# A two-layer residual RNN on one core: GpSimd works through each chunk of 16 steps in four equal parts, not in parts of 12 and 4

## The chip, the cores and the metric

The kernel runs on one core of one Trainium2 chip. The metric is the device time of one execution in microseconds; the median of several runs is compared. Besides the runs, one execution was recorded by the profiler, and all rows shown come from that.

## The reference

Two recurrent layers, one on top of the other, each with a residual connection. Batch 2, 2048 time steps, 512 features, all in float32:

```
def layer(x, h0, Wx, Wh, b):
    xW = einsum('ntd,dh->nth', x, Wx) + b
    def step(prev_h, xw):
        next_h = tanh(prev_h @ Wh + xw)
        return next_h, next_h
    _, h = scan(step, h0, swapaxes(xW, 0, 1))
    return swapaxes(h, 0, 1)

x = x + layer(x, cond_1024, L0_cond_Wx, L0_cond_Wh, L0_cond_b)
x = x + layer(x, cond_1024, L1_cond_Wx, L1_cond_Wh, L1_cond_b)
```

Layer 1's input at a time step is x plus layer 0's state at that step. The 2048 steps of a layer can only be done one after the other.

## The kernel before

Features lie on the 128 partitions, in M = 4 blocks. float32 operands of matmuls are split into two fp16 parts, a high one (rounded) and a low one (the rest). Time is cut into C = 128 chunks of U = 16 steps. X, the whole input, stays in SBUF, and states are added to it in place until it is the output.

Five engines run programs of their own, written in this order by hand and joined by semaphores:

- **TensorE** (`pe`): the main loop makes 127 passes, c = 1 to 127. A pass first projects layer 0's input of chunk c (`project(0)`) and layer 1's of chunk c-1 (`project(1)`): a bias matmul (L381) and 32 matmuls (L387) each. Then it does 16 times a recurrent step of layer 0 and one of layer 1, of 32 small matmuls each (L405), in two halves of the output features. A step waits for the state of the same layer's previous step, half by half (`h_ready`). Layer 0 runs one chunk ahead, so while one layer's state is being made, TensorE works for the other.
- **VectorE** (`dve`): for each step two reductions (L358), which sum the terms of the pre-activation out of PSUM, one for each half, and two state splits (L365): low half of the new state = fp32 state less its high half. `h_ready` follows from them.
- **ScalarE** (`act`): for each half two tanhs, to fp16 (L274, the high half of the state) and to fp32 into `h_chunk` (L276), then `tanh_done`. Ahead of the first step of a part it waits with `h_used` until GpSimd is done with the states that this part of `h_chunk` held in the chunk before (L271).
- **GpSimd** (`pool`): one `turn(c)` for each pass. It splits layer 0's input of the next chunk (`split_x0`, L194 and L196) once `project(0)` is done. Then it makes layer 1's input of chunk c, part by part (`split_x1`): it waits for the tanh of the part's last step, writes the high half of X + state (L208), adds the state to X (L201) and writes the low half (L213). Then, again part by part, it adds layer 1's states of chunk c-1 to X (`add_states`, L201). `project(1)` of the next pass waits for the last part's L213 by the count of `x_ready`, and the stores to the output, which SP issues, for the last `h_used`.
- **SP** (`sp`): loads, and nine stores of finished chunks.

The parts are `PARTS`: steps 0 to 11 and steps 12 to 15. The counts that a wait compares with are worked out from `PARTS` (`used`) or with the number of parts written out (`x_splits`).

Of the kernel before, what the change touches and what calls it, by code (L numbers as in the profile page):

```python
# [5 lines left out]
def residual_rnn_pair(nc, x_t, cond_t, wx0, wh0, b0, wx1, wh1, b1, out_t):  # L6
# [16 lines left out]
    U = 16  # L23
# [6 lines left out]
    NW = 32  # L30
    H = 2
    V = 8
    PARTS = (slice(0, 12), slice(12, U))
    BANK = 512
    GROUP = U * S * B
    MH = M // H
# [15 lines left out]
    with ExitStack() as ctx:  # L52
# [76 lines left out]
        def x_splits(l, c):  # L129


            if isinstance(c, int) and (l, c) == (0, 0):
                return 1
            return 3 * c + (-1, 4)[l]

        def used(c, part):

            return (c + 1) * len(PARTS) + part + 1

# [4 lines left out]
        def _(sp):  # L144
# [22 lines left out]
            for n in STORES:  # L167

                sp.wait_ge(h_used[1], used(c + n - 1, len(PARTS) - 1))
                sp.dma_start(out_t[:, c * CW:(c + n) * CW], X[:, c * CW:(c + n) * CW]).then_inc(stored, 16)  # L170
# [4 lines left out]
        def _(pool):  # L175
# [8 lines left out]
            def chunk(c):  # L184
                return X[:, bass.ds(c * CW, CW)].rearrange("p (m u b) -> p m u b", m=M, u=U)

            def wait_apart(what, value):

                pool.wait_ge(what, value)
                pool.sem_inc(pool_waited, 1)  # L190
# [8 lines left out]
            def add_states(l, c, part):  # L199
                now = PARTS[part]  # L200
                nc.gpsimd.tensor_tensor(chunk(c)[:, :, now, :], chunk(c)[:, :, now, :], h_chunk[l][:, :, now, :],  # L201
                                        ALU.add).then_inc(h_used[l], 1)

            def split_x1(c, part):

                now = PARTS[part]
                wait_apart(tanh_done[0], c * (H * U) + H * now.stop)
                nc.gpsimd.tensor_tensor(x_part[1][:, :, now, HI, :], chunk(c)[:, :, now, :], h_chunk[0][:, :, now, :],  # L208
                                        ALU.add).then_inc(x_hi[1], 1)
                add_states(0, c, part)  # L210
                wait_apart(h_used[0], used(c, part))
                wait_apart(x_hi[1], c * len(PARTS) + part + 1)
                nc.gpsimd.tensor_tensor(x_part[1][:, :, now, LO, :], chunk(c)[:, :, now, :], x_part[1][:, :, now, HI, :],  # L213
                                        ALU.subtract).then_inc(x_ready, 1)

            def turn(c, split0=True, layer0=True, layer1=True):
# [3 lines left out]
                if layer0:  # L220
                    if not isinstance(c, int) or c >= 1:
                        wait_apart(proj_done[1], c)
                    for part in range(len(PARTS)):
                        split_x1(c, part)
# [152 lines left out]
        def _(pe):  # L377
# [36 lines left out]
            pe.wait_ge(b_step, B_STEPS)  # L414
            pe.wait_ge(wx_ready[0], M)
            pe.wait_ge(x_ready, x_splits(0, 0))
            project(0)
            pe.wait_ge(wh_ready[0], M)
# [6 lines left out]
            with nc.Fori(1, C, engines=(mybir.EngineType.PE,)) as c:  # L425
                pe.wait_ge(x_ready, x_splits(0, c))
                pe.wait_ge(sum_ready[0], c * (U * H))
                project(0)
                pe.wait_ge(x_ready, x_splits(1, c - 1))
                pe.wait_ge(sum_ready[1], (c - 1) * (U * H))  # L430
                project(1)
                with nc.Fori(0, U, V, engines=(mybir.EngineType.PE,)) as u:
                    for v in range(V):
                        step(0, c * U + u + v)
                        step(1, (c - 1) * U + u + v)
# [33 lines left out]
```

## Time and profile before

| | |
|---|---|
| runs | median 3681.65 us (3681.63 to 3681.97, three runs) |
| profiled execution | 3676.21 us, span of the instructions 3674.4 us |
| TensorE granted clock | 0.997 of full speed over the span |
| TensorE busy | 3604.5 us, 98% |
| VectorE busy | 2418.1 us, 66% |
| ScalarE busy | 2029.3 us, 55% |
| GpSimd busy | 411.8 us, 11%, 1294 instructions |

Busy time counts each engine's compute instructions; matmuls are pipelined and overlap, so TensorE's 98% says that some matmul was under way, not that a new one started at every moment it could. In the rows, PE is TensorE's matmul, PEld its weight load, DVE VectorE, ACT ScalarE, POOL GpSimd.

### The profile page before, as it was taken

The numbers are of one execution on the slowest core, as the hardware profiler recorded it, in microseconds if no ns is written. First come the engines' busy times: TensorE is split into PE (matmuls) and PEld (weight loads), VectorE is DVE, ScalarE is ACT, GpSimd is POOL, SyncE is SP. The second block draws the span as 40 slices with busy tenths as digits, with TensorE's granted clock in tenths as the row PEclk, the third lists the DMA queues.
The fourth block names the chain that finished last, engine by engine and source line by source line (L and its number), as shares of the span: only waits on it lengthen the run. The fifth ranks groups of instructions, "written<-read, shape, count | busy, mean of one in ns | idle before, by whom it ended". The sixth has DMA issues, their size and how long they took to land.

```text
span 3674.4 us, 339636 instructions
## 1 busy us (share of the span) xinstructions
PE 3604.5 (98%) x139520; PEld 3566.7 (97%) x139520; DVE 2418.1 (66%) x16422; ACT 2029.3 (55%) x16401; POOL 411.8 (11%) x1294
## 2 busy tenths in 40 slices
PE   7999999999999999999999999999999999999998
PEld 7999999999999999999999999999999999999998
DVE  6666666666666666666666666666666666666665
ACT  4555555555555555555555555555555555555554
POOL 1111111111111111111111111111111111111110
PEclk9999999999999999999999999999999999999998
DMA  3000000000000000000000000000000000000000
GB/s 139 0 0 0 0 0 0 0 0 0 23 0 0 0 0 0 0 0 0 0 23 0 0 0 0 0 0 0 0 0 23 0 0 0 0 11 0 6 3 4
DMA packets 3972, 21.26 MB, mean 6 GB/s; under 512 B 472, under 2 KB 1008, under 8 KB 3312
## 3 DMA queue, kind: packets, MB, share of 16 engines
q1 hardware_dynamic: 3952, 20.99, 1.4%
q8 instruction: 13, 0.21, 0.0%
q14 instruction: 7, 0.06, 0.0%
HBM read 12.60 MB, written 8.39 MB: 6 GB/s over the span
## 4 chain that ended last, share of the span: by engine, by line
PE 97%; issue 1%; DVE 1%; ACT 1%; DMA 0%; POOL 0%; SPq 0%; POOLq 0%; ACTq 0%
PE banks L405 90%; PE banks L387 7%; PE banks L381 1%; ACT h_wide L274 0%; DVE h_wide L365 0%; ACT h_chunk L276 0%; DVE z_sum L358 0%; DMA w_f_x<-wx 0%; DVE w_part_h L318 0%; DVE w_part_x L318 0%; DVE b_tmp L306 0%; ACT w_part_x L261 0%; DVE b_part L309 0%; DVE b_rest L311 0%; SPq L148 0%
## 5 line engine op out<-in xcount | busy, mean ns | idle before, releaser
L405 PE MATMUL banks<-h_wide,w_part_h 128*128 128x32 f16 x131072 | 3347.4, 176 | 25.8 <-DVE h_wide L365 17.6
L405 PEld LDWEIGHTS banks<-h_wide,w_part_h 128*128 128x128 f16 x131072 | 3312.5, 96 | 51.0 <-DVE h_wide L365 21.2
L274 ACT ACTIVATE h_wide<-z_sum 128x4 f16<-128x4 f32 x8192 | 1625.6, 199 | 1638.7 <-DVE z_sum L358 1638.7
L365 DVE TENSOR_TENSOR h_wide<-h_chunk,h_wide 128x4 f16<-128x4 f32 x8192 | 1359.0, 167 | 921.8 <-ACT h_chunk L276 813.9
L358 DVE TENSOR_REDUCE z_sum<-banks 128x4 f32<-128x16 f32 x8192 | 1357.9, 171 | 327.6 <-PE banks L405 307.2
L276 ACT ACTIVATE h_chunk<-z_sum 128x4 f32<-128x4 f32 x8192 | 1553.6, 190 | 0.0
L208 POOL TENSOR_TENSOR x_part<-X,h_chunk 128x96 f16<-128x96 f32 (+1 forms) x256 | 81.6, 319 | 3080.4 <-ACT h_chunk L276 3080.4
L387 PE MATMUL banks<-x_part,w_part_x 128*128 128x64 f16 x8192 | 269.8, 194 | 0.0
L387 PEld LDWEIGHTS banks<-x_part,w_part_x 128*128 128x128 f16 x8192 | 261.0, 98 | 0.0
L201 POOL TENSOR_TENSOR X<-X,h_chunk 128x32 f32 (+2 forms) x512 | 158.4, 320 | 32.1 <-ACT h_chunk L276 26.1
L381 PE MATMUL banks<-b_select,b_part 128*128 128x128 f16 x256 | 57.6, 225 | 41.2 <-issue 30.1
L213 POOL TENSOR_TENSOR x_part<-X,x_part 128x32 f16<-128x32 f16 (+3 forms) x256 | 82.3, 322 | 87.4 <-POOL X L201 87.1
L381 PEld LDWEIGHTS banks<-b_select,b_part 128*128 128x128 f16 x256 | 24.7, 97 | 53.7 <-issue 52.1
L196 POOL TENSOR_TENSOR x_part<-X,x_part 128x128 f16<-128x128 f16 (+1 forms) x128 | 58.9, 460 | 23.8 <-PE banks L387 12.8
L194 POOL CAST x_part<-X 128x128 f16 (+1 forms) x128 | 37.5, 293 | 36.0 <-issue 29.6
L318 DVE SCALAR_TENSOR_TENSOR w_part_x<-w_f_x,w_part_x 128x512 f16<-128x512 f32 x8 | 5.6, 718 | 3.5 <-ACT w_part_x L261 3.4
L261 ACT ACTIVATE w_part_x<-w_f_x 128x512 f16<-128x512 f32 x8 | 4.8, 617 | 2.4 <-DMA w_f_x<-wx 2.4
L318 DVE SCALAR_TENSOR_TENSOR w_part_h<-w_f_h,w_part_h 128x512 f16<-128x512 f32 x8 | 5.2, 685 | 0.0
L261 ACT ACTIVATE w_part_h<-w_f_h 128x512 f16<-128x512 f32 x8 | 4.7, 616 | 0.9 <-DMA w_f_h<-wh 0.9
L180 POOL TENSOR_SCALAR_AFFINE_SELECT b_select<-b_select 128x128 f16<-128x128 f16 x3 | 2.2, 730 | 0.5 <-POOL b_select L177 0.2
L261 ACT ACT_TABLE_LOAD x1 | 1.3, 1283 | 0.7 <-PEq L461 0.7
L309 DVE COPY b_part<-b_tmp 4x128 f16<-4x128 f16 x6 | 1.2, 202 | 0.2
(14 smaller groups left out, 5.5 us busy)
## 6 DMA issues: line engine op xcount, KB each, us to landing
X<-x_t SPq DMA_DIRECT2D x1, 8064.0 KB, 27.3
out_t<-X SPq DMA_DIRECT2D x3, 2048.0 KB, 7.6
w_f_x<-wx SPq DMA_DIRECT2D x4, 512.0 KB, 4.5
w_f_h<-wh SPq DMA_DIRECT2D x4, 512.0 KB, 5.5
out_t<-X SPq DMA_DIRECT2D x1, 1024.0 KB, 4.4
out_t<-X SPq DMA_DIRECT2D x1, 512.0 KB, 2.7
out_t<-X SPq DMA_DIRECT2D x1, 256.0 KB, 2.0
X<-x_t SPq DMA_DIRECT2D x1, 128.0 KB, 4.2
```

Of the source, the lines that this page charges most:

```text
L194: nc.gpsimd.tensor_copy(x_part[0][:, :, :, HI, :], chunk(c)).then_inc(x_hi[0], 1)
L196: nc.gpsimd.tensor_tensor(x_part[0][:, :, :, LO, :], chunk(c), x_part[0][:, :, :, HI, :], ALU.subtract).then_inc(x_ready, 1)
L201: nc.gpsimd.tensor_tensor(chunk(c)[:, :, now, :], chunk(c)[:, :, now, :], h_chunk[l][:, :, now, :], ALU.add).then_inc(h_used[l], 1)
L208: nc.gpsimd.tensor_tensor(x_part[1][:, :, now, HI, :], chunk(c)[:, :, now, :], h_chunk[0][:, :, now, :], ALU.add).then_inc(x_hi[1], 1)
L213: nc.gpsimd.tensor_tensor(x_part[1][:, :, now, LO, :], chunk(c)[:, :, now, :], x_part[1][:, :, now, HI, :], ALU.subtract).then_inc(x_ready, 1)
L274: nc.scalar.activation(h_part[l][:, half(h), HI, :], z_sum[l][:, half(h), :], ACT.Tanh, scale=1.0 / WSCALE)
L276: nc.scalar.activation(h_chunk[l][:, half(h), u, :], z_sum[l][:, half(h), :], ACT.Tanh, scale=1.0 / WSCALE).then_inc(tanh_done[l], 1)
L358: nc.vector.tensor_reduce(z_sum[l][:, half(h), :], z_terms(l, h, u), AX.XY, ALU.add).then_inc(sum_ready[l], 1)
L365: nc.vector.tensor_tensor(h_part[l][:, half(h), LO, :], h_chunk[l][:, half(h), u, :], h_part[l][:, half(h), HI, :], ALU.subtract).then_inc ...
L381: last = nc.tensor.matmul(into.rearrange("p (m u s b) -> p m u s b", m=M, u=U, s=S)[:, :, :, HI, :], b_part[l][:, :], b_select[:, :, :, :] ...
L387: last = nc.tensor.matmul(banks[:, xw_at(l, m):xw_at(l, m) + GROUP], w_part["x", l][:, k, w, m * P:(m + 1) * P], x_part[l][:, k, :, :, :]. ...
L405: last = nc.tensor.matmul(banks[:, at:at + NW], w_part["h", l][:, k, w, (h * MH + m) * P:(h * MH + m + 1) * P], h_wide[l][:, k, :], start= ...
```

## The change

`PARTS` becomes four parts of 4 steps, and `x_splits`, TensorE's count of input splits, is written with the number of parts (before, 3c - 1 and 3c + 4; now 5c - 3 and 5c + 6). Everything else follows from these two.

```diff
-    PARTS = (slice(0, 12), slice(12, U))
+    PARTS = (slice(0, 4), slice(4, 8), slice(8, 12), slice(12, U))
...
             if isinstance(c, int) and (l, c) == (0, 0):
                 return 1
-            return 3 * c + (-1, 4)[l]
+            return (1 + len(PARTS)) * c + (1 - len(PARTS), 2 + len(PARTS))[l]
```

The order of instructions on TensorE and VectorE is the same as before. On GpSimd, this is the start of layer 1's input in the loop's body (of the rows, ISA and REGISTER_ALU set the registers for waits):

```order
-L208 TENSOR_TENSOR x_part_1<-X,h_chunk_0 128x4x12x2
-L201 TENSOR_TENSOR X<-X,h_chunk_0 128x4x24
+L208 TENSOR_TENSOR x_part_1<-X,h_chunk_0 128x4x4x2
+L201 TENSOR_TENSOR X<-X,h_chunk_0 128x4x8
 L189 ISA
 L189 ISA [waits h_used_0]
-L213 TENSOR_TENSOR x_part_1<-X,x_part_1 128x4x12x2 [waits x_hi_1]
+L213 TENSOR_TENSOR x_part_1<-X,x_part_1 128x4x4x2 [waits x_hi_1]
+L189 REGISTER_ALU
+L208 ISA [waits tanh_done_0]
```

The 12-step part's three instructions become three times three of 4 steps, each group behind a wait of its own for the tanh of its last step; the last part, steps 12 to 15, follows unchanged. This is the end of the same body, where layer 1's states are added:

```order
 L201 ISA [waits tanh_done_1]
-L201 TENSOR_TENSOR X<-X,h_chunk_1 128x4x24
+L201 TENSOR_TENSOR X<-X,h_chunk_1 128x4x8
+L189 REGISTER_ALU
+L201 ISA [waits tanh_done_1]
+L201 TENSOR_TENSOR X<-X,h_chunk_1 128x4x8
```

One 12-step add becomes three 4-step adds, each with its wait, ahead of the last add of 4 steps and of the loop's branch. On ScalarE, this is one place of the loop's body before, ahead of layer 0's time step 4 (h_wide gets the fp16 tanh, h_chunk the fp32 one):

```order
L274 ACTIVATE h_wide<-z_sum 128x2x2 [waits sum_ready_1]
L276 ACTIVATE h_chunk<-z_sum 128x2x2
L273 REGISTER_ALU
L274 ACTIVATE h_wide<-z_sum 128x2x2 [waits sum_ready_0]
L276 ACTIVATE h_chunk<-z_sum 128x2x2
```

and the same place now:

```order
L274 ACTIVATE h_wide<-z_sum 128x2x2 [waits sum_ready_1]
L276 ACTIVATE h_chunk<-z_sum 128x2x2
L271 REGISTER_ALU
L273 REGISTER_ALU [waits h_used_0]
L274 ACTIVATE h_wide<-z_sum 128x2x2 [waits sum_ready_0]
L276 ACTIVATE h_chunk<-z_sum 128x2x2
```

A register instruction and a wait for `h_used` come in ahead of the step's first tanh; likewise for layer 1, and at time step 8.

## Rows read from the trace of the kernel before

**Rows 1.** The page: span; busy time of each engine; the chain by line.

```profile
span 3674.4 us, 339636 instructions
...
PE 3604.5 (98%) x139520; PEld 3566.7 (97%) x139520; DVE 2418.1 (66%) x16422; ACT 2029.3 (55%) x16401; POOL 411.8 (11%) x1294
...
PE banks L405 90%; PE banks L387 7%; PE banks L381 1%; ACT h_wide L274 0%; DVE h_wide L365 0%; ACT h_chunk L276 0%; DVE z_sum L358 0%; DMA w_f_x<-wx 0%; DVE w_part_h L318 0%; DVE w_part_x L318 0%; DVE b_tmp L306 0%; ACT w_part_x L261 0%; DVE b_part L309 0%; DVE b_rest L311 0%; SPq L148 0%
```

**Rows 2.** Windows, line 405 alone: stretch, PE busy (matmuls), PEld busy, clock, DMA.

```profile
1810.13:1816.53 6.40, 6.40 (x262) 6.40 (x258) 1.00 0.00 0
1823.09:1829.49 6.40, 6.36 (x255) 6.26 (x252) 1.00 0.00 0
3454.49:3460.89 6.40, 6.40 (x262) 6.40 (x258) 1.00 0.00 0
3467.45:3473.85 6.40, 6.36 (x255) 6.26 (x252) 1.00 0.00 0
```

**Rows 3.** Timeline of VectorE: start, us, what (a pair) [idle before].

```profile
1809.88 0.35 DVE L365 TENSOR_TENSOR h_wide<-h_chunk,h_wide 128x4 f16<-128x4 f32 x2 [0.21 <-ACT h_chunk L276]
...
1816.31 0.35 DVE L365 TENSOR_TENSOR h_wide<-h_chunk,h_wide 128x4 f16<-128x4 f32 x2 [0.21 <-ACT h_chunk L276]
...
1822.84 0.36 DVE L365 TENSOR_TENSOR h_wide<-h_chunk,h_wide 128x4 f16<-128x4 f32 x2 [0.20 <-ACT h_chunk L276]
...
1823.65 0.44 DVE L365 TENSOR_TENSOR h_wide<-h_chunk,h_wide 128x4 f16<-128x4 f32 x2 [0.21 <-ACT h_chunk L276]
...
1824.53 0.35 DVE L365 TENSOR_TENSOR h_wide<-h_chunk,h_wide 128x4 f16<-128x4 f32 x2 [0.29 <-ACT h_chunk L276]
...
1829.44 0.35 DVE L365 TENSOR_TENSOR h_wide<-h_chunk,h_wide 128x4 f16<-128x4 f32 x2 [0.20 <-ACT h_chunk L276]
```

**Rows 4.** Line 365, whole run, then three moments: ns min/median/max, first and last start.

```profile
L365 DVE TENSOR_TENSOR h_wide<-h_chunk,h_wide x8192: 148/164/375, 13.7 to 3672.1; 128x4 f16<-128x4 f32 x200
...
L365 DVE TENSOR_TENSOR h_wide<-h_chunk,h_wide x1: 365/365/365, 1823.6 to 1823.6; 128x4 f16<-128x4 f32 x1
...
L365 DVE TENSOR_TENSOR h_wide<-h_chunk,h_wide x1: 210/210/210, 1824.5 to 1824.5; 128x4 f16<-128x4 f32 x1
...
L365 DVE TENSOR_TENSOR h_wide<-h_chunk,h_wide x1: 165/165/165, 1830.2 to 1830.2; 128x4 f16<-128x4 f32 x1
```

**Rows 5.** Timeline of GpSimd over the second half of the pass.

```profile
1823.26 0.39 POOL L208 TENSOR_TENSOR x_part<-X,h_chunk 128x96 f16<-128x96 f32 x1 [18.86 <-ACT h_chunk L276]
1823.61 0.39 POOL L201 TENSOR_TENSOR X<-X,h_chunk 128x96 f32 x1
1824.34 0.39 POOL L213 TENSOR_TENSOR x_part<-X,x_part 128x96 f16<-128x96 f16 x1 [0.35 <-POOL X L201]
1829.86 0.25 POOL L208 TENSOR_TENSOR x_part<-X,h_chunk 128x32 f16<-128x32 f32 x1 [5.13 <-ACT h_chunk L276]
1830.07 0.25 POOL L201 TENSOR_TENSOR X<-X,h_chunk 128x32 f32 x1
1830.66 0.25 POOL L213 TENSOR_TENSOR x_part<-X,x_part 128x32 f16<-128x32 f16 x1 [0.34 <-POOL X L201]
1830.95 0.59 POOL L201 TENSOR_TENSOR X<-X,h_chunk 128x96 f32 x2
...
1832.27 0.46 POOL L196 TENSOR_TENSOR x_part<-X,x_part 128x128 f16<-128x128 f16 x1 [0.18 <-POOL x_part L194]
```

**Rows 6.** Line 358, the pair of reductions that runs at 1823.26.

```profile
L358 DVE TENSOR_REDUCE z_sum<-banks x2: 167/171/175, 1823.1 to 1823.3; 128x4 f32<-128x16 f32 x2
```

**Rows 7.** Timeline of VectorE: the first state splits of the next pass.

```profile
1833.41 0.36 DVE L365 TENSOR_TENSOR h_wide<-h_chunk,h_wide 128x4 f16<-128x4 f32 x2 [0.17 <-ACT h_chunk L276]
```

**Rows 8.** Timeline of TensorE: the first matmul of the second projection.

```profile
1831.08 0.22 PE L381 MATMUL banks<-b_select,b_part 128*128 128x128 f16 x1
```

**Rows 9.** Timeline of ScalarE: the first tanhs of two steps.

```profile
1823.31 0.21 ACT L274 ACTIVATE h_wide<-z_sum 128x4 f16<-128x4 f32 x1 [0.31 <-DVE z_sum L358]
...
1824.20 0.21 ACT L274 ACTIVATE h_wide<-z_sum 128x4 f16<-128x4 f32 x1 [0.40 <-DVE z_sum L358]
```

## The prediction

> **What bounds the kernel now.** I read the page first: TensorE is busy for 98% of the span of 3674.4 us, and 90% of the chain that ended last are the recurrent matmuls of line 405 [rows 1]. GpSimd, the engine that the change rewrites, is busy for 11%. So the change can be worth something only where GpSimd makes TensorE wait. Busy time and the list of waits hardly show that, because the matmuls lie on top of one another in the pipeline and cover a gap of 100 or 200 ns between two starts. What shows such a gap is how many matmuls fall in windows of equal length.
>
> The main loop makes 127 passes, one for a chunk of 16 time steps (some 28.7 us each, the span over 128 chunks); in each pass TensorE does two projections and then 32 recurrent steps, in turn for layer 0 and layer 1. I count them from 0: step 2u is layer 0's time step u, step 2u+1 layer 1's. I follow the pass that ends at about 1831 us. In 6.40 us from its step 8 on, a quiet stretch, TensorE has 262 matmuls of line 405 in hand; in 6.40 us from step 24 on it has 255, and is still "busy" for 6.36 us [rows 2]. A pass near the end of the run shows the same 262 and 255. So TensorE loses 7 matmuls a pass, and loses them behind step 23.
>
> VectorE's timeline shows where. Each step has two reductions (line 358) and two state splits (line 365, which make the low fp16 half of the new state, for which TensorE waits). In the quiet stretch eight steps take 6.43 us from split to split (1809.88 to 1816.31), so 0.804 us a step; from 1822.84 to 1829.44 eight take 6.60 us [rows 3]. The pair of splits at 1823.65 is the first that is out of order: 0.44 us and not 0.35. Asked for alone, its first split lasts 365 ns where the median of all 8192 is 164, and the first of the pair at 1824.53 lasts 210 [rows 4]. GpSimd's timeline stands beside it [rows 5]. Its 12-step add (line 201, states added to X) starts at 1823.61 and lasts 0.39, to 1824.00; the struck split, begun at 1823.65, ends at about 1824.01. Its 12-step subtraction (line 213) runs from 1824.34 to 1824.73; the second struck split, begun at 1824.53, ends at 1824.74. Both times the split ends 10 to 20 ns behind the GpSimd instruction that it overlapped. So a GpSimd instruction that is already running holds up a state split until it is done.
>
> The Trainium skill has a rule for this (SBUF — State Buffer, "Who interferes with whom"): a VectorE instruction with two SBUF inputs contends with a GpSimd instruction that reads SBUF, and whoever starts first blocks the other. This trace agrees: 365 ns and not 164.
>
> The last part of the pass, already 4 steps long, is the test. Its add starts at 1830.07, lasts 0.25 and ends at 1830.32; the split beside it starts at 1830.25, so again under a running add, and takes 165 ns [rows 4, 5]. It is not held up at all: it would have ended at 1830.41 anyway, 90 ns behind the add. Its subtraction, 1830.66 to 1830.91, meets no split.
>
> **The change, part by part.** *Removed: the 12-step part.* Its add and subtraction of 0.39 us [rows 5] go from behind step 22. What they cost is the 7 matmuls: a step of 32 takes 0.804 us, so 25.1 ns each, 0.176 us a pass. VectorE's two stretches of eight steps give 6.60 less 6.43, 0.17 us. With 127 passes this is 22.4 us (21.6 by VectorE). The comparison already holds what stays: the quiet stretch is how steps 24 to 31 will run when the hold-up is gone.
>
> *Added: three 4-step parts, behind steps 6, 14 and 22.* Each issues what the last part issues now, 0.25 us an instruction [rows 5]. They start on the same event, the last tanh of the layer-0 step: the 12-step part's first instruction starts 0.39 us ahead of the next split (1823.26, 1823.65) and so does the last part's (1829.86, 1830.25). So each new add should run from 0.18 us ahead of the split to 0.07 behind its start, as the last part's does, and cost nothing. The subtraction lies 0.41 to 0.66 us behind the split's start. That pair of splits is over at 0.35, and the next pair comes at 0.80, so it meets no split. It meets the second reduction of the next step. The trace has a GpSimd instruction beside that reduction, line 208, which starts at 1823.26 and runs on for 0.39 us: the reduction lasts 175 ns, the other of its pair 167 [rows 6]. I take nothing; the bound from above, a reduction held to 20 ns behind the subtraction's end where it would end at some 0.59, is 90 ns for each of three parts.
>
> *Added: four adds for layer 1 at the end of the pass and not two.* Two run from 1830.95, 0.59 us in all, and behind them stand the two instructions of layer 0's input split; the second starts at 1832.27 and lasts to 1832.73 [rows 5]. The second add starts 0.34 us behind the first (0.59 less 0.25), so at that spacing two more move the input split by 0.68 us, to 1833.41. The first state split of the new pass starts at 1833.41 [rows 7]. So even then the one ends where the other starts, which by the last part is harmless. Cost 0; if it struck, about what the 12-step part costs, 0.2 us a pass. Who needs the input split is the next pass's projection, nearly a pass later.
>
> *Unmoved: the last part of layer 1's input.* It is the one that TensorE can wait for: its subtraction ends at 1830.91 [rows 5] and the second projection begins at 1831.08, with no idle time ahead of it [rows 8]. Its size and trigger stay, so its 0.17 us stays too.
>
> *Added: waits.* ScalarE gets a wait at time steps 4 and 8 of both layers, for adds of the chunk before, which are done by the start of the pass. Behind it stand that step's tanhs, and behind them the splits and TensorE. ScalarE sits idle for 0.31 us ahead of an ordinary step until VectorE's sum comes [rows 9], and this covers one register instruction. The wait at time step 12 exists now: ahead of that step's tanh at 1824.20 ScalarE is idle for 0.40 us, and VectorE ends it. Cost 0. GpSimd's extra busy time, about 1.4 us a pass (nine more short instructions and three long ones fewer for layer 0's parts, three more short adds and one long one fewer for layer 1: 12 × 0.25 less 4 × 0.39), goes into an engine that sits idle for 18.86 us ahead of its first part [rows 5]. SP's stores wait for the last part, which is no later.
>
> **Sum.** −22.4 us, nothing given back. On the profiled execution, 3676.21 us (span 3674.4 and 1.8 around it), that is 3653.8. The runs' median lies 5.4 us above that execution, so I take the sum from the median: 3681.65 − 22.4 = **3659.2 us**, −0.6%. A measurement of this kernel can tell about 0.2% (7.4 us) from no change.
>
> **Rivals.** *(1) The part boundary costs, not the length (the slower side).* At time step 12 ScalarE has its wait too, and GpSimd's part as a whole falls there. If the loss belonged to any of these, three boundaries would cost 0.176 us each: 2 × 22.4 more, 3726 us. For it: loss and wait coincide in place. Against it: the lost time is inside VectorE's split, which ends with the add. It decides if a short add ends later than about 0.14 us behind the split's start (164 less 20 ns); in the last part it is 0.07.
>
> *(2) A split under a running add starts over behind it.* Then each short add costs its rest, 70 ns, at three places. The hold-ups of now are 201 and 46 ns, 247, and TensorE loses 176, so some 35 ns of each are covered. That is +105 to +210 ns a pass (with that cover and without) against −176: 3673 to 3686 us, middle 3679. Against it: the last part's split takes 165 ns. Read strictly, the Trainium skill (SBUF — State Buffer, "Who interferes with whom") says this, since the loser is fully blocked for the whole instruction; by it the sum would be that middle.
>
> *(3) A short instruction hits another one:* the subtractions the second reductions, at most 3 × 90 = 270 ns against 176, so +12 us, 3694; or layer 0's input split the first state split, 0.2 us a pass, which eats the gain: about 3682.
>
> *(4) Something else holds TensorE as long behind step 23,* 3681.65. Against it: in the quiet stretch nothing does.
>
> **How the numbers follow.** Forecast 0.86, its own range 3656 to 3662 (one matmul more or less in the count is 3.2 us); (1) 0.03; (2) 0.04; (3) 0.04, half for each form; (4) 0.03. Range 3655 to 3668, which also takes in part of the gain being lost, as one hold-up of 70 ns a pass would. Faster by over 0.2%: 0.89 (the forecast, the low end of (2) and milder forms of (3)); within 0.2%: 0.06; slower: 0.05.
>
> **What would show it.** In the changed kernel's trace: 262 matmuls in both windows of a pass; no state split over some 170 ns in the main loop; splits 0.80 us apart behind step 23; GpSimd with short parts alone; layer 0's input split ended before the first state split of the pass. I am wrong if splits behind steps 6 or 14 last over 200 ns, if a reduction beside a subtraction grows past 175 ns, or if TensorE's second projection waits for GpSimd.

## The result, and the profile after

| | before | after |
|---|---|---|
| runs, median | 3681.81 us (3681.63 to 3682.14, four runs) | 3659.60 us (3659.29 to 3660.50, four runs) |
| profiled execution, span | 3674.4 us | 3657.4 us |
| GpSimd busy | 411.8 us | 596.4 us |

The change makes the kernel faster by 22.2 us: the ratio is 0.9941, with an interval of 0.9929 to 0.9953. The forecast was 3659.2 us, within 3655 to 3668.

The page of the changed kernel: span, and busy time of each engine.

```profile
span 3657.4 us, 343708 instructions
...
PE 3590.6 (98%) x139520; PEld 3566.1 (98%) x139520; DVE 2392.5 (65%) x16422; ACT 2028.1 (55%) x16401; POOL 596.4 (16%) x2318
```

GpSimd has 1024 instructions more and 184.6 us more to do, and the kernel is faster. TensorE is busy for 98% as before, so this row says nothing of the gain. The windows do. These are the same two stretches of a pass as in [rows 2], from step 8 and from step 24:

```profile
1801.47:1807.87 6.40, 6.40 (x261) 6.40 (x258) 1.00 0.00 0
1814.43:1820.83 6.40, 6.40 (x262) 6.40 (x258) 1.00 0.00 0
```

Where there were 262 and 255 matmuls there are 261 and 262. The 7 behind step 23 are back, and one is missing in the stretch that was quiet (what it is worth is told below, under the three 4-step parts). GpSimd's timeline of that pass shows the first part, the third and the last with what follows it:

```profile
1801.73 0.25 POOL L208 TENSOR_TENSOR x_part<-X,h_chunk 128x32 f16<-128x32 f32 x1 [5.49 <-ACT h_chunk L276]
1801.94 0.25 POOL L201 TENSOR_TENSOR X<-X,h_chunk 128x32 f32 x1
1802.54 0.25 POOL L213 TENSOR_TENSOR x_part<-X,x_part 128x32 f16<-128x32 f16 x1 [0.35 <-POOL X L201]
...
1814.62 0.25 POOL L208 TENSOR_TENSOR x_part<-X,h_chunk 128x32 f16<-128x32 f32 x1 [5.48 <-ACT h_chunk L276]
1814.83 0.25 POOL L201 TENSOR_TENSOR X<-X,h_chunk 128x32 f32 x1
1815.42 0.25 POOL L213 TENSOR_TENSOR x_part<-X,x_part 128x32 f16<-128x32 f16 x1 [0.34 <-POOL X L201]
...
1821.86 0.25 POOL L213 TENSOR_TENSOR x_part<-X,x_part 128x32 f16<-128x32 f16 x1 [0.34 <-POOL X L201]
1822.15 1.08 POOL L201 TENSOR_TENSOR X<-X,h_chunk 128x32 f32 x4
...
1824.01 0.46 POOL L196 TENSOR_TENSOR x_part<-X,x_part 128x128 f16<-128x128 f16 x1 [0.19 <-POOL x_part L194]
```

VectorE's state splits beside them, of steps 6 and 7, 14 to 16, 22 and 23, 30, and the first of the next pass (reductions left out).

```profile
1801.23 0.36 DVE L365 TENSOR_TENSOR h_wide<-h_chunk,h_wide 128x4 f16<-128x4 f32 x2 [0.21 <-ACT h_chunk L276]
1802.03 0.36 DVE L365 TENSOR_TENSOR h_wide<-h_chunk,h_wide 128x4 f16<-128x4 f32 x2 [0.21 <-ACT h_chunk L276]
...
1807.68 0.36 DVE L365 TENSOR_TENSOR h_wide<-h_chunk,h_wide 128x4 f16<-128x4 f32 x2 [0.21 <-ACT h_chunk L276]
1808.48 0.36 DVE L365 TENSOR_TENSOR h_wide<-h_chunk,h_wide 128x4 f16<-128x4 f32 x2 [0.21 <-ACT h_chunk L276]
1809.36 0.37 DVE L365 TENSOR_TENSOR h_wide<-h_chunk,h_wide 128x4 f16<-128x4 f32 x2 [0.17 <-ACT h_chunk L276]
...
1814.21 0.35 DVE L365 TENSOR_TENSOR h_wide<-h_chunk,h_wide 128x4 f16<-128x4 f32 x2 [0.21 <-ACT h_chunk L276]
1815.02 0.35 DVE L365 TENSOR_TENSOR h_wide<-h_chunk,h_wide 128x4 f16<-128x4 f32 x2 [0.21 <-ACT h_chunk L276]
...
1820.65 0.35 DVE L365 TENSOR_TENSOR h_wide<-h_chunk,h_wide 128x4 f16<-128x4 f32 x2 [0.22 <-ACT h_chunk L276]
...
1824.58 0.36 DVE L365 TENSOR_TENSOR h_wide<-h_chunk,h_wide 128x4 f16<-128x4 f32 x2 [0.17 <-ACT h_chunk L276]
```

Eight steps from 1814.21 to 1820.65 now take 6.44 us, where the same eight took 6.60 [rows 3], and the quiet eight from 1801.23 to 1807.68 take 6.45. Taken alone, the first split of the pairs at 1802.03 and 1815.02, every reduction of the run, then every split of the run, those from 100 to 3600 us and those of step 7 of the first pass:

```profile
L365 DVE TENSOR_TENSOR h_wide<-h_chunk,h_wide x1: 177/177/177, 1802.0 to 1802.0; 128x4 f16<-128x4 f32 x1
...
L365 DVE TENSOR_TENSOR h_wide<-h_chunk,h_wide x1: 163/163/163, 1815.0 to 1815.0; 128x4 f16<-128x4 f32 x1
...
L358 DVE TENSOR_REDUCE z_sum<-banks x8192: 158/174/177, 13.1 to 3654.5; 128x4 f32<-128x16 f32 x200
...
L365 DVE TENSOR_TENSOR h_wide<-h_chunk,h_wide x8192: 153/164/259, 13.7 to 3655.1; 128x4 f16<-128x4 f32 x200
...
L365 DVE TENSOR_TENSOR h_wide<-h_chunk,h_wide x7938: 162/164/184, 100.2 to 3599.5; 128x4 f16<-128x4 f32 x199
...
L365 DVE TENSOR_TENSOR h_wide<-h_chunk,h_wide x2: 244/252/259, 50.3 to 50.5; 128x4 f16<-128x4 f32 x2
```

The split that lasted 365 ns [rows 4] lasts 163. Behind step 6 one lasts 177: the first part's instruction starts 0.30 us ahead of the split and not 0.39, so its add ends 0.16 behind the split's start. From 100 to 3600 us no split is longer than 184 ns; the only two over 200 are those behind step 6 in the first of the 127 passes. No reduction is longer than 177 ns, though each subtraction runs beside one; in the kernel before the longest is 177 too.

### The profile page after: what moved, and what is told of

Read it like the earlier page. It is cut to its first block, busy times and chain, and to the rows that moved or that the text cites. A ratio compares the mean times of both kernels' runs of the same rounds, so it can differ in the third digit from the quotient of the medians.

```text
span 3657.4 us, 343708 instructions
## 1 busy us (share of the span) xinstructions
PE 3590.6 (98%) x139520; PEld 3566.1 (98%) x139520; DVE 2392.5 (65%) x16422; ACT 2028.1 (55%) x16401; POOL 596.4 (16%) x2318
## 4 chain that ended last, share of the span: by engine, by line
PE 97%; issue 1%; DVE 1%; ACT 1%; DMA 0%; POOL 0%; SPq 0%; POOLq 0%; ACTq 0%
PE banks L405 90%; PE banks L387 7%; PE banks L381 1%; ACT h_wide L274 0%; ACT h_chunk L276 0%; DVE h_wide L365 0%; DVE z_sum L358 0%; DMA w_f_x<-wx 0%; DVE w_part_h L318 0%; DVE w_part_x L318 0%; POOL x_part L208 0%; DVE b_tmp L306 0%; DVE b_rest L311 0%; DVE b_part L309 0%; ACT w_part_x L261 0%
## 5 line engine op out<-in xcount | busy, mean ns | idle before, releaser
L208 POOL TENSOR_TENSOR x_part<-X,h_chunk 128x32 f16<-128x32 f32 x512 | 130.3, 254 | 2776.8 <-ACT h_chunk L276 2776.8
L201 POOL TENSOR_TENSOR X<-X,h_chunk 128x32 f32 (+1 forms) x1024 | 258.1, 252 | 40.0 <-ACT h_chunk L276 25.5
L213 POOL TENSOR_TENSOR x_part<-X,x_part 128x32 f16<-128x32 f16 (+1 forms) x512 | 129.5, 253 | 173.3 <-POOL X L201 173.1
```

## The experiments

The kernel before had medians of 3681.8, 3677.4, 3679.9 and 3677.2 us in the four sets of runs, each set on one chip. So each result is given as the difference of medians to the kernel before in the same set.

**Which half of the change.** `PARTS` was made a pair, one tuple for each layer, and the counts (`used`, `x_splits`) take the layer's own length. Against the changed kernel:

```diff
-    PARTS = (slice(0, 4), slice(4, 8), slice(8, 12), slice(12, U))
+    PARTS = ((slice(0, 4), slice(4, 8), slice(8, 12), slice(12, U)),
+             (slice(0, 12), slice(12, U)))
```

> Layer 1's input in four parts, layer 1's states added in parts of 12 and 4 as before. Theory (the gain is the 12-step add and subtraction no longer running under VectorE's state splits, 0.176 us a pass): all of the gain is here, 3658 to 3661 us, no state split over 190 ns. Rival (the adds at the end of the pass, where there are now four, bring the gain): 3681.8 us. Rival (ScalarE's added waits or the number of parts matter by themselves): in between.

Measured: 3654.22 against 3677.36 us, −23.1, ratio 0.9938 (0.9922 to 0.9955). The other way round (layer 0's parts 12 and 4, layer 1's four):

> The other half alone: layer 1's input in parts of 12 and 4, layer 1's states added in four parts. Theory: nothing of the gain, 3680 to 3683 us, the split behind step 22 still at 365 ns. Rival (the adds bring the gain): 3659.6 us.

Measured: 3677.02 against 3677.36 us, −0.3, ratio 1.0000 (0.9990 to 1.0009). The state splits of the whole run, min/median/max, with four parts for layer 1's input and then with four for the adds:

```profile
L366 DVE TENSOR_TENSOR h_wide<-h_chunk,h_wide x8192: 154/164/234, 13.8 to 3648.4; 128x4 f16<-128x4 f32 x200
```

```profile
L366 DVE TENSOR_TENSOR h_wide<-h_chunk,h_wide x8192: 148/164/369, 13.9 to 3672.7; 128x4 f16<-128x4 f32 x200
```

So layer 1's input carries all of the gain and the adds none. The longest split goes with it: 369 ns where the 12-step part remains, though with four parts for layer 1's input one split, at 50 us in the first pass, lasts 234, more than the 190 expected.

**How the loss depends on length.**

```diff
-    PARTS = (slice(0, 4), slice(4, 8), slice(8, 12), slice(12, U))
+    PARTS = (slice(0, 4), slice(4, 12), slice(12, U))
```

> Parts of 4, 8 and 4 steps: the middle one falls behind step 22, as the 12-step part did. Theory (a split ends some 20 ns behind a GpSimd instruction that was running when it came): at 0.25 us for 4 steps and 0.39 for 12, an instruction of 8 steps lasts 0.32; the add then runs to 0.21 us behind the split's start, so the split lasts some 230 ns and not 164. 66 ns less up to 35 ns of cover, 127 passes: 4 to 8 us slower than with four parts, 3664 to 3668 us. Rival (only the wait at a part's boundary costs, whatever its length): not slower than 3659.6 us, with one boundary fewer. Rival (any instruction over the length of 4 steps costs as much as the 12-step one): 3681.8 us.

Measured: 3660.01 against 3677.36 us, −17.4, ratio 0.9952 (0.9936 to 0.9969). Against the −23.1 of the run with four parts on the same chip it is 5.8 us slower, inside the 4 to 8 expected. GpSimd behind step 22, and the split:

```profile
1815.42 0.32 POOL L201 TENSOR_TENSOR X<-X,h_chunk 128x64 f32 x1
```

```profile
L365 DVE TENSOR_TENSOR h_wide<-h_chunk,h_wide x1: 232/232/232, 1815.5 to 1815.5; 128x4 f16<-128x4 f32 x1
```

The add ends at 1815.74; the split, which VectorE's timeline has at 1815.53, ends 232 ns later at 1815.76, 20 ns behind it. The rivals by which length doesn't matter, or all lengths over 4 steps cost the same, fall.

**The same length at another place.**

```diff
-    PARTS = (slice(0, 4), slice(4, 8), slice(8, 12), slice(12, U))
+    PARTS = (slice(0, 8), slice(8, 12), slice(12, U))
```

> Parts of 8, 4 and 4 steps: the long one falls behind step 14, just ahead of the branch of TensorE's inner loop, where TensorE is late anyway. Theory: the split of step 15 is held up to some 230 ns as in the run with 4, 8 and 4, but TensorE does not wait for it there: 3657 to 3660 us. Rival (a hold-up of a split always costs TensorE its length): 3664 to 3668 us as with 4, 8 and 4.

Measured: 3654.31 against 3677.36 us, −23.1, ratio 0.9938 (0.9921 to 0.9954). The split behind step 14 is held up as before:

```profile
L365 DVE TENSOR_TENSOR h_wide<-h_chunk,h_wide x1: 230/230/230, 1806.1 to 1806.1; 128x4 f16<-128x4 f32 x1
```

The hold-up is the same, 230 and 232 ns, and costs nothing here and 5.7 us behind step 22. A held-up split costs time only where TensorE waits for it. At this place TensorE is late by itself: in the changed kernel, where no split is held up behind step 14, the splits of steps 15 and 16 are 0.88 us apart (1808.48 and 1809.36, above) and not 0.80, at the branch of TensorE's inner loop.

**ScalarE's added waits alone**, in the kernel before:

```diff
+                if u in (4, 8):
+                    act.wait_ge(h_used[l], used(c - 1, 0))
                 for h in range(H):
                     act.wait_ge(sum_ready[l], halves(c, u, h))
```

> The kernel before (parts of 12 and 4), with ScalarE also waiting at time steps 4 and 8 of both layers, on the count that it has waited for at step 0. Theory: one register instruction and a wait that is long met lie in ScalarE's idle 0.31 us; 3681 to 3683 us. Rival (a part boundary costs by ScalarE's wait): slower by up to 0.18 us for each of two boundaries a pass, up to 3726 us.

Measured: 3680.52 against 3679.87 us, +0.7, ratio 1.0001 (0.9991 to 1.0011). The waits cost nothing that can be told.

**A GpSimd instruction that has nothing to do with the data.** To the changed kernel, two adds of the 12-step size on private buffers:

```diff
+            def idle(c):
+                wait_apart(idle_done, 2 * c + 1)
+                wait_apart(tanh_done[0], c * (H * U) + H * 6)
+                for out in idle_out:
+                    nc.gpsimd.tensor_tensor(out[:, :, :], idle_in[:, :, :], idle_in[:, :, :],
+                                            ALU.add).then_inc(idle_done, 1)
...
                         split_x1(c, part)
+                        if part == 0:
+                            idle(c)
```

> Four parts as in the change, and behind the first part two adds of the 12-step size on buffers that nothing else reads or writes, released by the tanh of layer 0's time step 5 (step 10). The output is complete. Theory (a running GpSimd instruction that reads SBUF holds up a state split, whatever its data): the second add strikes a split of step 11 and the time goes back by 16 to 26 us, to 3676 to 3686 us. Rival (the loss came from the data, X or the state, or from the wait for the part): 3660 us.

Measured: 3659.31 against 3679.87 us, −20.6, ratio 0.9944 (0.9927 to 0.9960). And with memsets in their place:

```diff
-                    nc.gpsimd.tensor_tensor(out[:, :, :], idle_in[:, :, :], idle_in[:, :, :],
-                                            ALU.add).then_inc(idle_done, 1)
+                    nc.gpsimd.memset(out[:, :, :], 0.0).then_inc(idle_done, 1)
```

> As the run with two idle adds, but two memsets of a private buffer in their place, which read nothing from SBUF; their length is not known ahead, some 0.4 us by the size. The output is complete. By the Trainium skill (SBUF — State Buffer, Who interferes with whom) a VectorE instruction with two SBUF inputs contends only with a GpSimd instruction that reads: 3659 to 3661 us, splits at 164 ns. Rival (any running GpSimd instruction holds up a split): the split of step 11 ends behind the memset, 3665 to 3686 us.

Measured: 3657.12 against 3679.87 us, −22.8, ratio 0.9937 (0.9921 to 0.9954). GpSimd, the split of step 11 and the splits of the whole run, with idle adds:

```profile
1805.36 0.65 POOL L223 TENSOR_TENSOR idle_out<-idle_in 128x96 f32<-128x96 f32 x2 [2.09 <-ACT h_chunk L289]
```

```profile
L378 DVE TENSOR_TENSOR h_wide<-h_chunk,h_wide x1: 202/202/202, 1805.8 to 1805.8; 128x4 f16<-128x4 f32 x1
```

and with idle memsets:

```profile
1803.31 0.77 POOL L223 MEMSET idle_out<- 128x384 f32 x2 [2.06 <-ACT h_chunk L288]
```

```profile
1803.80 0.35 DVE L377 TENSOR_TENSOR h_wide<-h_chunk,h_wide 128x4 f16<-128x4 f32 x2 [0.21 <-ACT h_chunk L288]
```

```profile
L377 DVE TENSOR_TENSOR h_wide<-h_chunk,h_wide x8192: 153/164/166, 13.8 to 3652.8; 128x4 f16<-128x4 f32 x200
```

The adds end at 1806.01 and the split, begun at 1805.82, lasts 202 ns, to some 10 to 20 ns behind them. The memsets run until 1804.08, so over the whole of the pair that begins at 1803.80, and it lasts 0.35 us as ever; no split of that run is longer than 166 ns. By the time alone the rival of the run with adds would stand (3660 us, 21.8 less than 3681.8; measured 20.6 less). The splits decide, and the kind of result is as expected: an add on private data holds up a split, so it is not the data, and a memset does not. The Trainium skill (SBUF — State Buffer, "Who interferes with whom") has the contention with a GpSimd instruction that reads SBUF and not with one that only writes it; these two runs agree, 202 ns against 166 at most. Whether it is the reading, or something else in which an add differs from a memset, they do not separate. The size was not as expected: I had forecast 16 to 26 us and the adds are 2.2 us slower than the memsets (3659.17 to 3660.75 against 3655.60 to 3658.01). I had taken 0.39 us for each, and the pair takes 0.65 us in all and so ends 0.19 us behind the split's start, where the 12-step add of the kernel before ended 0.35 behind it. 2.2 us are 17 ns a pass, of a hold-up of 38 ns. That this run would bring back the whole loss was wrong.

**The last part.** Parts of 8 and 8 steps, `PARTS = (slice(0, 8), slice(8, U))`:

> Parts of 8 and 8 steps. Theory: the first is harmless behind step 14. The last part's three instructions are each some 70 ns longer, so its subtraction ends 0.2 us later, where it ended 0.17 us ahead of the second projection's first matmul; TensorE then waits there for 0.04 to 0.14 us a pass, and the time is 3664 to 3677 us. Rival (the projection has more cover than the trace shows): 3659 us. Rival (the last part costs by striking the split of step 31): the same split is held up, but nothing waits for it until the next pass, so no more than 3659 us by this alone.

Measured: 3683.07 against 3679.87 us, +3.2, ratio 1.0009 (1.0000 to 1.0019). Neither my range nor a rival had it. GpSimd's last subtraction and TensorE's two projections:

```profile
1835.15 0.32 POOL L213 TENSOR_TENSOR x_part<-X,x_part 128x64 f16<-128x64 f16 x1 [0.34 <-POOL X L201]
```

```profile
1834.43 0.23 PE L381 MATMUL banks<-b_select,b_part 128*128 128x128 f16 x1 [0.25 <-issue]
...
1835.61 0.23 PE L381 MATMUL banks<-b_select,b_part 128*128 128x128 f16 x1
```

The second projection begins 1.18 us behind the first, where it is 0.99 in the changed kernel (1821.25 and 1822.24, below), and 0.14 us behind the subtraction's end at 1835.47. So TensorE waits 0.19 us a pass, the whole of the delay: 127 × 0.19 is 24 us, and from the −23.1 of the parts 8, 4 and 4 to +3.2 it is 26. The 0.17 us of the kernel before were not cover but, but for some 0.03, the time in which GpSimd's signal reaches TensorE's next matmul. Again with a last part of 5 steps, `PARTS = (slice(0, 8), slice(8, 11), slice(11, U))`:

> Parts of 8, 3 and 5 steps: the last part one step longer than 4. By the run with 8 and 8 the last part's subtraction has no cover ahead of the second projection (TensorE starts 0.13 us behind it at the earliest). One more step makes each of the three instructions some 17 ns longer, the subtraction's end 50 ns later. Theory (no cover): TensorE waits 40 to 50 ns a pass, 5 to 6.5 us slower than 8, 4 and 4, so 17 to 18 us faster than before. Rival (some 50 ns of cover, and the loss with 8 and 8 is of another kind): 23 us faster than before.

Measured: 3662.15 against 3677.16 us, −15.0, ratio 0.9960 (0.9946 to 0.9974). That is 7.6 us slower than the variant of the same set with layer 1's input in 8, 4 and 4 and the adds in 12 and 4 (3654.56, below), 60 ns a pass and more than the 5 to 6.5 us expected: no cover. The subtraction and the projections there, and the projections of the changed kernel:

```profile
1823.22 0.27 POOL L213 TENSOR_TENSOR x_part<-X,x_part 128x40 f16<-128x40 f16 x1 [0.34 <-POOL X L201]
```

```profile
1822.56 0.23 PE L381 MATMUL banks<-b_select,b_part 128*128 128x128 f16 x1 [0.22 <-issue]
...
1823.62 0.23 PE L381 MATMUL banks<-b_select,b_part 128*128 128x128 f16 x1
```

```profile
1821.25 0.23 PE L381 MATMUL banks<-b_select,b_part 128*128 128x128 f16 x1 [0.22 <-issue]
...
1822.24 0.22 PE L381 MATMUL banks<-b_select,b_part 128*128 128x128 f16 x1
```

**Is there a better version?** The change again, and layer 1's input in 8, 4 and 4 with the adds in 12 and 4, on one chip:

> The changed kernel as it is, beside the kernel before and the two variants here on one chip: 20 to 24 us faster than before, as at first.

> Layer 1's input in parts of 8, 4 and 4 (the long part behind step 14, where TensorE did not wait), layer 1's states added in parts of 12 and 4. Theory: nothing is left to gain, since no split that TensorE waits for is held up; within 2 us of the change. Rival (the change still loses some 13 ns a pass behind step 6, where its split lasts 182 ns, and by its four adds at the end): 1.5 to 4 us faster than the change.

Measured against 3677.16 us: the change 3654.36 (−22.8, 0.9939, 0.9922 to 0.9956), the other 3654.56 (−22.6, 0.9938, 0.9921 to 0.9954). They are the same, so the rival by which the change still loses 1.5 to 4 us falls. So are the four parts for layer 1's input alone and 8, 4 and 4. Nothing here beats the change.

## Why the prediction was right, point by point

- **What bounds.** Right. TensorE lost 7 matmuls a pass behind step 23, and with the 12-step part gone it has them back.
- **Removed, 0.176 us a pass, 22.4 us in all.** Measured 22.2, and 22.8 when it was run again. That it came so near is partly luck: one matmul more or less in the count is 3.2 us. And the spans of the two profiled executions differ by 17.0 us only (3674.4 and 3657.4), while the same changed kernel's second profile has 3650.9: one profile against another from another set cannot give the sum to a microsecond; runs of one set can. How the sum is made up was not right. I had some 35 ns of each of the two hold-ups covered. In the kernel before, three windows of 0.20 us in steps 24 and 25, line 405 alone:

```profile
1823.65:1823.85 0.20, 0.20 (x15) 0.20 (x11) 1.00 0.00 0
1823.86:1824.06 0.20, 0.17 (x7) 0.06 (x3) 1.00 0.00 0
1824.70:1824.90 0.20, 0.20 (x15) 0.20 (x12) 1.00 0.00 0
```

In the middle one no matmul starts; the 7 in hand began before it. The last matmul of step 24 starts at 1823.85 and the first of step 25, which needs the split that ended at 1824.01, at 1824.07: 0.22 us where 25 ns is usual. Ahead of step 26, which needs the split of 210 ns, there is no such gap. So here the add's hold-up costs all of it and the subtraction's nothing: TensorE is late already when that one falls.

- **Why the 12-step part cost.** Shown from four sides: which half (layer 1's input alone −23.1 us, the adds alone −0.3), length (the split lasts 163, 232 and 365 ns with 4, 8 and 12 steps), place (230 ns for nothing behind step 14), and an add on private data that does it too while a memset does not.
- **Three 4-step parts at no cost.** Right in the cost, not in every split. Behind steps 14 and 22 the split is untouched. Behind step 6 it lasts 177 ns, against "no state split over some 170", and in the first pass 244 and 259, over the 200 ns that I had named as a sign of being wrong: I had carried the last part's 0.39 us lead over to the first part, and it is 0.30. No cost of it can be told. The missing matmul is not its price, since in the second profile of the change the split behind step 6 lasts 179 ns and both windows of that pass have their 262:

```profile
L365 DVE TENSOR_TENSOR h_wide<-h_chunk,h_wide x1: 179/179/179, 1827.0 to 1827.0; 128x4 f16<-128x4 f32 x1
...
1826.40:1832.80 6.40, 6.40 (x262) 6.40 (x258) 1.00 0.00 0
1839.36:1845.76 6.40, 6.40 (x262) 6.40 (x258) 1.00 0.00 0
```

And the run with memsets has no split over 166 ns and gains 22.8 us, the change 22.2 and 22.8.

- **Reductions.** Right: none is held up by a subtraction.
- **Four adds at the end.** Right. They take 1.08 us, 0.49 more than the two; the input split ends at 1824.47 and the first state split begins at 1824.58.
- **The last part stays.** Right that nothing changes there, and wrong about its margin: the 0.17 us that I let stand as its own is almost all signal time. The change didn't touch it; parts of 8 and 8 did, and my forecast for them failed by it.
- **ScalarE's waits, cost 0.** Right, by the run that has them alone.
- **Rivals.** (1), the boundary, falls by the waits alone and by 4, 8 and 4. (2), starting over, falls by the same run: its add had 0.21 us left when the split began, and 0.21 and 0.16 us make 0.37, where 0.232 was measured. So the strict reading that it rests on is not what this chip does. (3) and (4) didn't come.

## What to carry to other kernels

Where a long instruction of a mostly idle engine holds up a short one that the bound engine waits for, cut the long one until it ends inside the short one's own time; the idle engine's busy share may rise for that. Look for such a loss by counting the starts of the bound engine in equal windows and by asking for the slowest of the instructions it waits for, since neither busy time nor the list of waits shows a gap of 0.2 us. And an interval between a signal and its use is cover only as far as it exceeds the shortest one seen: test it with a step of delay before relying on it.

## What the runs showed of the hardware

- A state split held up by a GpSimd add doesn't start over behind it: it ends 10 to 20 ns behind the add whatever the add's length (0.25, 0.32 and 0.39 us), so it costs at most what the add overhangs.
- A memset of 0.42 us on GpSimd, over a pair of state splits, costs them nothing (166 ns at most).
- From the end of GpSimd's subtraction to the matmul that waited for it are 0.13 to 0.14 us.
- GpSimd's first part starts 0.09 us later, against the split, in the changed kernel than the other parts do. It is not its place in the pass: with parts of 4, 8 and 4 steps, and in the runs with idle adds and memsets, the first part stands behind step 6 too and starts 0.39 us ahead of the split. With 4, 8 and 4:

```profile
1802.18 0.25 POOL L208 TENSOR_TENSOR x_part<-X,h_chunk 128x32 f16<-128x32 f32 x1 [5.67 <-ACT h_chunk L276]
...
1802.57 0.36 DVE L365 TENSOR_TENSOR h_wide<-h_chunk,h_wide 128x4 f16<-128x4 f32 x2 [0.21 <-ACT h_chunk L276]
```

What does it is open.
